# Every fourth copy of the transposed probabilities moved from VectorE to ScalarE in a local attention

## The edit

ScalarE gets a function that copies the transposes of one unit to `pT` and counts them on a semaphore of its own, `pT_act`. It serves the units with u % 4 == 2. In ScalarE's order the copy of unit u stands ahead of the exponentials of unit u+5; the copy of unit 14 stands behind the last exponentials. VectorE leaves these units out, and TensorE waits for both counters.

```diff
+BY_ACT = (2,)
...
+    pT_act = sem("pT_act")
...
+    def evac_pT_act(act, it, u):
+        act.wait_ge(pT_ps, 1 + it * NT * PAIRS + u + 1)
+        act.wait_ge(o_ps, 1 + it * NT * PAIRS + u - 1)
+        k0 = 1 if u < PAIRS else 0
+        nc.scalar.activation(pT[:, u % 2, :, :].rearrange("p (j k) t -> p j k t", j=2)[:, :, k0:, :],
+                             ps[:, 4 + u % 2, :].rearrange("p (j k t) -> p j k t", j=2, k=2)[:, :, k0:, :],
+                             ACT.Copy).then_inc(pT_act, 1)
+
+    def pT_copied(pe, it, n):
+        by_act = n // PAIRS * len(BY_ACT) + sum(k in BY_ACT for k in range(n % PAIRS))
+        pe.wait_ge(pT_rdy, 1 + it * NT * (PAIRS - len(BY_ACT)) + n - by_act)
+        pe.wait_ge(pT_act, 1 + it * NT * len(BY_ACT) + by_act)
...
                 for u in range(NT * PAIRS):
                     w = u // PAIRS
+                    if u >= AHEAD and (u - AHEAD) % PAIRS in BY_ACT:
+                        evac_pT_act(act, it, u - AHEAD)
                     act.wait_ge(nb_rdy, 1 + it * NT * PAIRS + u + 1)
...
+                for u in range(NT * PAIRS - AHEAD, NT * PAIRS):
+                    if u % PAIRS in BY_ACT:
+                        evac_pT_act(act, it, u)
                 evac_oT(act, it, NT - 2)
                 evac_oT(act, it, NT - 1)
...
-                    evac_pT(u)
+                    if u % PAIRS not in BY_ACT:
+                        evac_pT(u)
                     if u + AHEAD < U:
                         masked_max(u + AHEAD)
...
                 def transpose_p(u):
...
-                    pe.wait_ge(pT_rdy, 1 + it * NT * PAIRS + max(0, u - 1))
+                    pT_copied(pe, it, max(0, u - 1))
...
                 def weigh_v(u):
...
-                    pe.wait_ge(pT_rdy, 1 + it * NT * PAIRS + u + 1)
+                    pT_copied(pe, it, u + 1)
```

## The computation

```python
def local_attention(q, k, v):
    ...
    bk, bv = (look_around(bk), look_around(bv))   # own window and the one before
    ...
    sim = jnp.einsum('bhwid,bhwjd->bhwij', bq, bk)
    ...
    mask = (i < j) | (i > j + WINDOW) | (j == -1)
    sim = jnp.where(mask, -jnp.finfo(sim.dtype).max, sim)
    attn = jax.nn.softmax(sim, axis=-1)
    out = jnp.einsum('bhwij,bhwjd->bhwid', attn, bv)
```

## Baseline

| | |
|---|---|
| time, median of 3 runs | 3958.3 us (3954.27 to 3963.62) |
| the profiled execution: own time / span | 3960.21 / 3958.3 us |
| TensorE matmul busy | 3522.2 us (89%) |
| VectorE busy | 2832.3 us (72%) |
| ScalarE busy | 2006.0 us (51%) |
| GpSimd busy | 1713.3 us (43%) |
| mean granted TensorE clock | 0.964 |

### Profiler output for the unedited kernel

One profiled execution on the slowest core, in us unless ns is written; L12 is line 12 of the kernel. 1 busy time (PEld: TensorE's weight loads), 2 busy tenths in 40 slices (PEclk: granted clock), 3 DMA queues, 4 the chain that ended last, 5 costly groups with the idle time before them and its releaser, 6 DMA issues.

```text
span 3958.3 us, 89534 instructions
## 1 busy us (share of the span) xinstructions
PE 3522.2 (89%) x31126; PEld 2213.1 (56%) x31126; DVE 2832.3 (72%) x6346; ACT 2006.0 (51%) x4602; POOL 1713.3 (43%) x1635
## 2 busy tenths in 40 slices
PE   5999999999999999668899889899898898998986
PEld 3444444444444444335666666666666666666665
DVE  3666666666666666467888887888878878878861
ACT  1444444444444444344655665656555656565552
POOL 2323232323222222135555565555656555646441
PEclk9999999999999999878999999999999999999986
DMA  2000000000000000111111111111111112111110
GB/s 115 1 17 0 16 0 16 0 16 0 16 0 16 0 16 0 52 39 29 35 27 31 42 35 34 45 22 43 35 22 49 37 25 45 30 43 33 21 42 6
DMA packets 299001, 104.16 MB, mean 26 GB/s; under 512 B 273265, under 2 KB 286833, under 8 KB 297841
## 3 DMA queue, kind: packets, MB, share of 16 engines
q1 hardware_dynamic: 298624, 99.33, 10.2%
HBM read 73.87 MB, written 25.95 MB: 25 GB/s over the span
## 4 chain that ended last, share of the span: by engine, by line
PE 24%; DVE 13%; ACT 8%; issue 8%; POOL 2%; DMA 2%; SPq 1%; DVEq 0%; POOLq 0%; ACTq 0%
DVE d_acc L1565 4%; PE d_ps L1967 3%; PE d_ps L2085 3%; PE d_ps L2104 3%; PE d_ps L1929 3%; PE d_ps L1893 2%; PE d_ps L2070 2%; DVE d_m L1576 1%; ACT d_on L1389 1%; DVE d_AT L1614 1%; POOL d_qk L1181 1%; PE d_ps L1946 1%; PE d_ps L1938 1%; ACT d_acc L1311 1%; PE d_ps L2080 1%
## 5 line engine op out<-in xcount | busy, mean ns | idle before, releaser
L242 POOL TENSOR_TENSOR f_qk<-f_m 128x512 f32<-128x512 f32 x128 | 162.9, 1273 | 786.1 <-DVE f_m L440 786.1
L1565 DVE SCALAR_TENSOR_TENSOR d_acc<-d_ps,d_cw,d_acc 128x511 f32<-128x511 f32 (+2 forms) x594 | 438.8, 744 | 63.5 <-ACT d_acc L1311 49.5
L1893 PE MATMUL d_ps<-d_xnT,d_wqkv 128*128 128x512 f32 x792 | 407.8, 641 | 10.2 <-DVE d_acc L1565 10.2
L256 POOL TENSOR_TENSOR f_pr<-f_pr,f_rinv 128x512 f32<-128x512 f32 (+1 forms) x256 | 238.2, 933 | 223.1 <-DVE f_rinv L494 223.1
L727 PE MATMUL f_ps<-f_m,f_w 128*128 128x512 f32 (+1 forms) x704 | 308.5, 594 | 14.5 <-DVE f_m L519 14.5
L338 ACT ACTIVATE f_pr<-f_sm,f_nb,f_qsc 128x256 f32<-128x256 f32 (+1 forms) x512 | 288.9, 565 | 63.4 <-DVE f_nb L477 59.7
L1346 ACT ACTIVATE d_m<-d_qk 128x512 f32<-128x512 f32 x130 | 81.6, 628 | 405.4 <-POOL d_qk L1181 405.4
L1186 POOL TENSOR_TENSOR d_rn<-d_ss,d_mhalf 128x8 f32<-128x8 f32 x129 | 222.6, 1726 | 142.4 <-DVE d_ss L1586 141.3
L1227 POOL TENSOR_TENSOR d_on<-d_on,d_gsb 128x1024 f32<-128x1024 f32 x32 | 75.5, 2359 | 443.2 <-ACT d_on L1389 411.8
L727 PEld LDWEIGHTS f_ps<-f_m,f_w 128*128 128x128 f32 (+1 forms) x704 | 131.3, 188 | 188.9 <-issue 185.0
L471 DVE CUSTOM_DVE_ANT_0 f_sm<-f_ps,f_mask 128x256 f32<-128x256 f32 (+1 forms) x512 | 189.2, 406 | 63.4 <-PE f_ps L645 53.3
(11 more groups left out here) (214 smaller groups left out, 8833.2 us busy)
## 6 DMA issues: line engine op xcount, KB each, us to landing
d_wqkv<-in_dwqkv SPq DMA_DIRECT2D x33, 768.0 KB, 4.2
blocks_scratch<-d_LT SPq DMA_DIRECT2D x128, 64.0 KB, 2.0
d_T<-inverse_scratch SPq DMA_DIRECT2D x128, 64.0 KB, 2.2
f_xin<-in_x SPq DMA_DIRECT2D x9, 512.0 KB, 4.4
d_xnT<-xnT_scratch SPq DMA_DIRECT2D x9, 512.0 KB, 4.9
xnT_scratch<-f_xT SPq DMA_DIRECT2D x8, 512.0 KB, 3.5
gate_scratch<-f_gate SPq DMA_DIRECT2D x8, 512.0 KB, 2.6
d_xnG<-xnT_scratch SPq DMA_DIRECT2D x8, 512.0 KB, 3.4
```

What stands on the lines that cost most here:

```text
L256: nc.gpsimd.tensor_tensor(pu, pu, rinv[:, w, h:h + 2].rearrange("p (j o) -> p j o", o=1) .to_broadcast([P, 2, 2 * P - k0]), ALU.mult).then ...
L1565: V.scalar_tensor_tensor(out=a[:, k:], in0=ps[:, CV_BANK[n], 0:T - k], scalar=cw[:, X, s * CT + t, TAPS - 1 - k:TAPS - k], in1=a[:, k:], o ...
L1893: last = mm(ps[:, CV_BANK[n], :], wqkv[:, X, k, t * P:(t + 1) * P], xnT[:, k, :], start=k == 0, stop=k == KC - 1)
```

## On the chip

The kernel now needs 2.0% more time.

The change makes the kernel slower: 4037.2 us (median of four runs, 4018.2 to 4040.2) against 3956.7 us, a ratio of 1.0197 with a 95% interval of 1.0182 to 1.0213. That is 80 us, twice the 40 us forecast, and above the range of 3978 to 4016.

A forecast was written before the change was run, and what follows sets the result against it. The prediction took TensorE to bound a full attention pass, at 1.81 us per unit. Stalls of 2.5 us a pass make 40 us over sixteen passes: 3958 + 40 = 3998 us, range 3978 to 4016 eight times in ten.

The forecast's parts named there:

- TensorE sets the pace of an attention pass, and VectorE's copy is not on the path: First phase, full pipe: TensorE bound at 1.81 us per unit; taking a 0.67 us copy off VectorE shortens nothing.
- The rival, that VectorE sets the pace and 32 us would be saved: First phase: three copies of 0.67 us come off each pass, 32 us in all, giving 3926 us; chance of faster 0.10.
- ScalarE's copy for unit u runs behind the exponentials of u+4 and holds up the weighing of v by 1.0 us: First phase: ScalarE's 0.57 us copy ends near 508.5, not 507.36; weighing starts near 508.7, not 507.72, stalling TensorE 1.0 us.
- 1.0 us each for units 2 and 6, half of that for unit 10, nothing for unit 14, 2.5 us a pass: First phase: stalls per attention pass, unit 10 counted half, unit 14 in the drain free; 40 us over sixteen passes.
- The second phase is untouched: Everything after the sixteen attention passes: the change was claimed to leave it untouched, so no time was added for it.

## Review

### Why the forecast had the direction right and half of the size

The kernel became 80 us slower for two reasons. In the first phase, ScalarE's copy stands behind exponentials that it does not need, and TensorE waits for it: 46 us, of which 6 are a lower clock in two batches. In the second phase, 52 more instructions in TensorE's stream moved the program so that two of the four bursts of short matmuls in a batch are mostly cut by gaps of 2.2 to 2.8 us, in which TensorE waits for its own instructions. That phase took 33.5 us longer; the 52 instructions alone, without the change, made it 23.6 us longer. Below, an attention pass is one of the sixteen passes of the first phase; it goes through units 0 to 15, each a window and a pair of heads.

- **TensorE sets the pace of an attention pass, and VectorE's copy is not on the path: right.** With the copies on ScalarE but one unit earlier in its order, a batch of two passes took 198.46 us against 198.53 before the change. Four copies less per pass on VectorE gained nothing that counts. The rival, that VectorE sets the pace and 32 us would be saved, is ruled out by this.
- **ScalarE's copy for unit u runs behind the exponentials of u+4 and holds up the weighing of v by 1.0 us: right in kind, and close in size.** The trace of the change shows TensorE waiting 1.29, 0.84 and 0.84 us for the copies of units 2, 6 and 10. Moving the copy ahead of those exponentials removed all of it.
- **1.0 us each for units 2 and 6, half of that for unit 10, nothing for unit 14, 2.5 us a pass: the sum held, by luck, and the terms did not.** Unit 10 held TensorE up as long as unit 6, 0.84 us; unit 14 did cost nothing. The three waits make 2.98 us; waits for VectorE's copies, which the forecast did not count, fell by 0.56 us, so 2.4 us remain, and a pass measured 2.48 us longer. Sixteen passes make 39.7 us, as forecast.
- **Left out: the clock in the first phase.** In two batches the granted clock, full throughout before the change apart from the end of the phase, fell for some 6 us, right behind the wait of 1.28 us for the copy of unit 2. That took another 6 us in sum.
- **"The second phase is untouched": the step that failed.** The forecast put it at nothing; it took 33.5 us more. Its source is untouched, but its instructions stand 52 further on in TensorE's stream. With 52 instructions (waits that are met at once) added between the phases of the kernel before, and nothing else, that kernel took 3982.5 us for 3956.8, its second phase 23.6 us more, and the same bursts were cut at the same matmuls. The remaining 10 us are not traced to a cause: four kernels with gaps at these same places lost between 20.7 and 33.5 us in this phase, and four executions of the changed kernel lie 22 us apart. With 204 more added to the changed kernel the gaps vanished and the second phase took 2270.4 us from TensorE's first matmul, against 2305.5 with the change and 2272.0 before. Shifting the start by 3 and 13 us with the same instructions left the second phase within 5 us, so the start is not the cause.

What fills a gap is shown by the trace of the change: in each of its 12 gaps the queue for instructions moves a packet of 16384 bytes that begins within 0.3 us of TensorE's stop, and TensorE goes on 1.3 to 1.6 us after its end. In the kernel before, such a packet comes right behind the burst, where TensorE has four long matmuls (1.98 us) to work on. The Trainium skill, Runtime: NRT & Kernel Launch, section Instruction fetch mechanics, states that instructions are refilled in blocks of 256 while the current ones execute, and that crossing into a new block is mostly hidden. On the size of a block the runs agree: 52 and 204 more instructions together restored the old behaviour, and the gaps of a batch are 1536 = 6 x 256 apart. On the hiding they agree for the kernel before; with the change two blocks a batch were mostly not hidden, at 2.2 to 2.8 us a gap. How often a gap shows stayed open: with the change and its idle matmuls (whose result nothing reads) cut from 512 to 256 columns, the second phase took 2292.7 us with 11 gaps at the same places.

### What to carry to other kernels

When a copy moves to another engine, ask where that engine's program order puts it: time the work that stands ahead of it against the moment when the consumer needs it, not the engine's busy share. When an edit adds instructions to TensorE, the stages behind it need not be untouched: look for idle time that the trace puts down to "issue" inside a burst of short matmuls, see whether the queue for instructions moves a packet there, and try some instructions more ahead of it before judging the edit by its total. Judge such an edit by the time of the edited stage and of the rest apart.

### What the runs showed of the hardware that was not expected

- A burst of 128 matmuls of 32x32 runs in 1.4 us and can be cut by 2.2 to 2.8 us while 16384 bytes of instructions arrive; 52 instructions more, far ahead of it, decide that. The same transfer right behind the burst, beside four long matmuls, cost nothing that shows.
- A gap is not priced by its length. Behind a wait of 1.60 us and a gap of 2.56 us the granted clock was 0.61 in the next 4 us, and four long matmuls took 3.50 us for 1.98. But over the whole phase gaps of 33.5 us in sum went with 23.6 us lost when only the 52 instructions were added, and gaps of 30.1 us with 33.5 us lost with the change.
- Waits that are met at once are not free: with 408 of them added ahead of the second phase, TensorE's idle time there was 51.2 us for 31.2.
